# Results of batches B-4 and B-3 turned to token order by the DMA queue instead of TensorE, and one relu pair moved from VectorE to ScalarE

## The edit

Batches B-4 and B-3 take the queue's way: each is split by `split_y`, turned by `turned_out`, and finished by `add_low` and `result_turned`. Their `y_transposes` on TensorE go. In VectorE's order, `result_turned(B-4)` stands behind `attended(B1)`, and `result_turned(B3)` behind the last relus of the tail. The relu pair of `h3` for groups 2 and 3 of batch B-2 goes from VectorE to ScalarE, behind ScalarE's own pair; `split_y(B3)` takes its place on VectorE. Waits are altered to match. (B1, B2, B3 are B-1, B-2, B-3.)

```diff
 @ sync (the DMA queue)
             pipeline(sp, turn, *MAIN_LOOP)
+            turned_out(B - 4)
             store(B - 4, Q2)
+            turned_out(B3)
             store(B3, Q3)
             store(B2, Q2)
 @ gpsimd
             pipeline(pool, turn, *MAIN_LOOP)
+            add_low(B - 4)
             wait(pool, n2["cen"], B)
             middle(B1, xn[:, Q1, :])
+
+            add_low(B3)
 @ tensor
             def ctx_transposes(b):
                 wait(pe, s_ctx, b + 1)
-                wait(pe, s_out if isinstance(b, int) and b == B1 else s_y, b - 2)
+                wait(pe, s_y, b - 2)
...
                 if has(0):
                     scores(i, q, 3)
-                if isinstance(i, int) and i == B1:
-                    y_transposes(B - 4, ps_c)
...
             second_last(1, 1, h2, ps_c, s_l2)
-            y_transposes(B3, bank[2])
             pe.wait_ge(end["yn_t_dve"], 1)
...
-            pe.wait_ge(s_out, B3 + 1)
+            pe.wait_ge(s_y, B3 + 1)
 @ scalar
             def add_bo(b, bank):
                 wait(act, s_wo, b + 1)
-                if isinstance(b, int) and b >= B3:
-                    wait(act, s_ytt, b - B3 + 1)
-                else:
-                    wait(act, s_y_lo, b)
+                wait(act, s_y_lo, b)
...
             for g in range(2):
                 relu(h3[:, group(g)], group_bank((bank[3], ps_c), g), wide_bias(1, 1, g), s_h3)
+            act.wait_ge(s_l2, 2 * B2 + 2)
+            for g in (2, 3):
+                relu(h3[:, group(g)], group_bank((bank[3], ps_c), g), wide_bias(1, 1, g), end["h3_late"])
 @ vector
             def result(b, q, bank, x_m):
-                wait(dve, s_ytt, b - B + 5)
+                wait(dve, s_ytt, b - B2 + 1)
...
-                if has(-3) and not (isinstance(i, int) and i == B1):
+                if has(-3):
                     split_y(i - 3)
...
-            result(B - 4, Q2, ps_c[:, :], batch(h_all, B - 4))
             ctx_out(B1)
             attended(B1, Q1)
+            result_turned(B - 4, Q2)
             squares(1, n2, B1, ysq)
...
-            for n in range(2):
-                dve.wait_ge(s_wide[n], 16 * NG)
-            dve.wait_ge(s_wo, B3 + 1)
-            dve.wait_ge(s_l2, 2 * B2 + 2)
-            for g in (2, 3):
-                relu(h3[:, group(g)], group_bank((bank[3], ps_c), g), wide_bias(1, 1, g), end["h3_late"])
+            split_y(B3)
+            dve.wait_ge(s_wide[0], 16 * NG)
             dve.wait_ge(s_in, 2 * B)
...
-            result(B3, Q3, bank[2], batch(h_all, B3))
             for n in range(2):
                 dve.wait_ge(end["l1"], 2 * n + 2)
                 relu(h2_end[:, group(n + 2)], ...)
             for n in range(2):
                 dve.wait_ge(end["l2"], 2 * n + 2)
                 relu(h3_end[:, group(n + 2)], ...)
+            result_turned(B3, Q3)
             result(B2, Q2, bank[0], batch(h_all, B2))
```

## What the kernel has to compute

```python
h = tok_mlp(x)                                   # 16 x 1024 x 64
n = layernorm(h)
h = h + softmax(n @ n.T / sqrt(64)) @ n          # per batch
y = layernorm(h).reshape(-1, 64)
u = relu(y @ Wi.T + bi)                          # 64 -> 128
for l in range(2):
    u = relu((u @ Ws[l].T + bs[l]) + (u @ Wr[l, e].T + br[l, e]) + u)   # e: the expert of the token
out = h + (u @ Wo.T + bo)                        # 128 -> 64, in token order
```

## Where the time went without the edit

| | |
|---|---|
| time, median of 3 runs | 344.20 us (344.19 to 344.42) |
| profiled execution | 344.23 us, span 342.1 us |
| TensorE (PE) busy | 332.7 us, 97% of the span |
| VectorE (DVE) busy | 264.3 us, 77% |
| ScalarE (ACT) busy | 254.2 us, 74% |
| GpSimd (POOL) busy | 153.7 us, 45% |
| chain of waits that ended last | PE 88%, DVE 8%, ACT 1%, DMA 0% |
| last operation of an engine ends | 338.9 us into the span |

### Its profile

One profiled execution on the slowest core, in us unless ns is written; L12 is line 12 of the kernel. 1 busy time (PEld: TensorE's weight loads), 2 busy tenths in 40 slices (PEclk: granted clock), 3 DMA queues, 4 the chain that ended last, 5 costly groups with the idle time before them and its releaser, 6 DMA issues.

```text
span 342.1 us, 7276 instructions
## 1 busy us (share of the span) xinstructions
PE 332.7 (97%) x2122; PEld 139.0 (41%) x2122; DVE 264.3 (77%) x454; ACT 254.2 (74%) x495; POOL 153.7 (45%) x159
## 2 busy tenths in 40 slices
PE   6989999999999999999999999999999999999995
PEld 2424333333443434443434444434443434343553
DVE  7899958647676888787988798878888896846563
ACT  1268796668787979788787878787878787777772
POOL 4201321173645465647373737383647465613210
PEclk9999999999999999999999999999999999999998
DMA  5400230044343535454545453544454545544303
GB/s 178 146 27 3 45 81 0 2 92 136 89 117 95 122 89 145 103 131 115 131 92 154 92 153 90 145 101 130 90 152 94 152 92 144 124 131 137 86 0 92
DMA packets 76682, 35.02 MB, mean 102 GB/s; under 512 B 65686, under 2 KB 74456, under 8 KB 76536
## 3 DMA queue, kind: packets, MB, share of 16 engines
q1 hardware_dynamic: 74916, 32.13, 37.9%
q0 software_dynamic: 192, 2.25, 1.8%
q10 hardware_dynamic: 1556, 0.43, 0.5%
HBM read 2.74 MB, written 4.46 MB: 21 GB/s over the span
## 4 chain that ended last, share of the span: by engine, by line
PE 88%; DVE 8%; ACT 1%; issue 1%; DMA 0%; SPq 0%; DVEq 0%; ACTq 0%
PE ps_o L649 34%; PE ps_s L599 26%; PE ps_a L677 3%; PE ps_c L712 3%; PE ps_c L657 3%; PE ps_a L695 2%; PE ps_b L698 2%; PE ps_a L698 2%; PE ps_b L695 2%; PE ps_a L696 2%; PE ps_b L696 2%; PE ps_o L634 1%; PE ps_a L634 1%; DVE table L1104 1%; PE ps_s L787 1%
## 5 line engine op out<-in xcount | busy, mean ns | idle before, releaser
L907 ACT ACTIVATE probs<-ps_s 128x1024 f32<-128x1024 f32 x128 | 130.6, 1036 | 10.7 <-PE ps_s L599 8.3
L649 PE MATMUL ps_o<-probs,xn 128*64 128x512 f32 x512 | 118.0, 599 | 0.0
L599 PE MATMUL ps_s<-lo_hi,hi_lo 64*128 64x512 f16 x256 | 76.7, 378 | 0.0
L599 PE MATMUL ps_s<-hi_lo,lo_hi 64*128 64x512 f16 x256 | 75.8, 378 | 0.0
L505 POOL TENSOR_TENSOR lnstat<-lnstat,minus_half 128x8 f32<-128x8 f32 x31 | 60.9, 1964 | 2.4
L649 PEld LDWEIGHTS ps_o<-probs,xn 128*64 128x64 f32 x512 | 33.5, 136 | 66.7 <-issue 60.7
L1214 DVE SCALAR_TENSOR_TENSOR h_lo<-h_hi,h 128x512 f16<-128x512 f16 x56 | 46.1, 822 | 5.8
L511 POOL TENSOR_TENSOR hl<-xn,hl 128x512 f16<-128x512 f32 x16 | 18.6, 1160 | 68.2 <-DVE hl L1190 68.2
L599 PE MATMUL ps_s<-hi_lo 64*128 64x512 f16 x128 | 48.1, 376 | 0.0
L599 PE MATMUL ps_s<-lo_hi 64*128 64x512 f16 x128 | 48.1, 376 | 0.0
L1209 DVE TENSOR_SCALAR h_hi<-h 128x512 f16<-128x512 f32 x56 | 31.1, 555 | 16.4 <-ACT h L930 16.4
(11 more groups left out here) (207 smaller groups left out, 592.9 us busy)
## 6 DMA issues: line engine op xcount, KB each, us to landing
wsel<-table SPq DMA_DIRECT2D x56, 193.0 KB, 2.2
lo_hi<-hi_lo SPq DMA_DIRECT2D x32, 128.0 KB, 2.3
out_h<-y_out SPq DMA_DIRECT2D x15, 256.0 KB, 2.6
stage<-in_experts POOLq DMA_DIRECT2D x1, 2064.0 KB, 8.0
wide<-stage SPq DMA_DIRECT2D x8, 129.0 KB, 2.1
hi_lo<-hl SPq DMA_TRANSPOSE x16, 3.1
out_h<-y_out SPq DMA_DIRECT2D x4, 64.0 KB, 1.9
yn_t<-hl SPq DMA_TRANSPOSE x15, 3.1
```

Of the source, the lines that this page charges most:

```text
L599: m = pe.matmul(ps_s[:, c % 2, f * HALF:(f + 1) * HALF], keys[f][:, c * P:(c + 1) * P], queries[f][:, f * HALF:(f + 1) * HALF], start=(n = ...
L649: m = pe.matmul(ps_o[f * D:(f + 1) * D, :], xn[:, q, c * D:(c + 1) * D], probs[:, c, f * HALF:(f + 1) * HALF], start=(c == 0), stop=(c == ...
L907: act.activation(probs[:, c, :], ps_s[:, c % 2, :], ACT.Exp, scale=float(D) ** -0.5, accum_out=denom[:, q, c:c + 1]).then_inc(s_exp, 1)
```

## Measured

The edit hardly moved the run time (+0.16%).

The changed kernel takes 344.74 us (median; 344.51 to 344.97) against 344.17 us before: ratio 1.0016, 95% interval 1.0011 to 1.0022. It is slower by 0.57 us, where 0.3 us less was forecast. The profiled span went from 342.1 to 342.9 us, 0.8 us more, so some 0.3 us of time was gained outside the span.

A forecast was written before the change was run, and what follows sets the result against it. TensorE was taken to bound the kernel up to its last matmul, the stores behind it; 0.59 + 0.25 - 0.13 = 0.7 us gained, less 0.4 for the stores, gave 0.3 us less: 343.9 us, range 343.2 to 344.7.

The forecast's parts named there:

- The stores give some of this back: At the end: B-3's result starts only after VectorE's last relu, so 768 KB move together, ending 0.4 us later.
- The bunching, 0.4 us: Stores at the end: 768 KB in one stretch, 3.6 us at 215 GB/s, end 0.4 us later than before.
- TensorE's 0.7 us: TensorE's last matmul was to come about 0.7 us earlier: 0.59 + 0.25 - 0.13.
- The first transposes, of B-4: On TensorE: their 0.59 us goes in full, since no wait stands between them and the following matmuls.
- The delay that B-4's turned result was to cause on VectorE: Ahead of the sum of squares: 0.77 us in a 0.70 us gap delays the last normalisation by about 0.13 us.
- The second transposes, of B-3: On TensorE: of 0.44 us only about 0.25 is gained, as the output matmul waits for ScalarE's moved relu pair, 0.83.
- The rival named: Ahead of the sum of squares: VectorE waits, the tail shifts 1 to 1.5 us, about 345.1 us; chance of slower 0.16.

## Review

### Why the prediction was wrong

**The cause.** The prediction took 0.7 us off TensorE's path, gave 0.4 back to stores that move together, and forecast 343.9 us. Measured were 344.74, against 344.17 before. What it missed is a buffer. The staged results of batches B-3 and B-1 share one half of the output tile, so VectorE may write B-1's result only when B-3's store has landed. The change moves B-3's result behind VectorE's last relus; its store, issued at 336.17, lands 2.60 us later, and VectorE idles 2.00 us until 338.85 with its input ready at 337.07. With a tile of its own for the last result, and no other difference, the changed kernel took 343.65 us: the wait costs 1.09 us, more than the change gains. With the shared half kept, but B-3's result put ahead of those relus, it took 343.78 us, though TensorE then finished 0.70 us later. So it is the landing of that one store, and not TensorE or the bandwidth, that set the end.

**The step that failed.** It was "The stores give some of this back", where the late result of B-3 was priced by its bytes alone: 768 KB at 215 GB/s, with the last small stores in the queue behind. The prediction took it that VectorE's last results stay right behind TensorE, and didn't ask who next writes the half of the tile that this store reads. Wait and tile were in the kernel before; there the store had moved by 334.9 and the wait cost nothing. With the change it costs the 1.09 us above.

**The landing time.** The Trainium skill, "DMA: Bandwidth & Descriptors", section "Anatomy of one DMA — SWDGE (gpsimd) path", puts a DMA at about 2.0 us plus its bytes over 436 GB/s, most of the 2.0 us because the semaphore fires only when the last byte is confirmed landed; an estimate by it for 256 KB is 2.6 us. The fit is for DMAs issued from GpSimd and this one is issued from the sync engine. The trace agrees in the total, 2.60 us, but not in its parts: at the 215 GB/s or so that it shows, the bytes alone take 1.2 us, which leaves 1.4 for the rest.

**The bunching, 0.4 us.** This is what the prediction gave back because three stores, 768 KB, would move together at the end. The size was right. With the last result in its own tile, leaving out B-3's store took the time from 343.65 to 343.20 us, 0.45 less. In the changed kernel itself the transfers never run in one stretch, because the last small ones are issued only after the wait.

**TensorE's 0.7 us.** This is what the prediction took off TensorE's path: 0.59 and 0.25 for the transposes that go, less 0.13 for a delay on VectorE. The sum came out about right by luck, since the errors of its terms cancel. The last transposes start 0.75 us earlier in the trace (337.27 against 338.02), of which 0.12 is there before the change acts (at 313.60 against 313.72): 0.63.
- The first transposes, of B-4 (0.59 us), were to count in full, since no wait was seen between them and the following matmuls. Ahead of the transposes of the last context only 0.26 of it is left (322.04 against 322.42, less the 0.12), because TensorE waits there for VectorE's copy of that context. That the copy is late because VectorE was slowed beside GpSimd is argued from the overlaps. The change of this batch alone gave 343.94 us against 344.20, which agrees in size but isn't clear of no change.
- The delay that B-4's turned result was to cause on VectorE, ahead of the sum of squares (0.13), did not come: the reduction starts 0.03 us after ScalarE's squares end, before as after.
- The second transposes, of B-3, gave 0.36 us and not 0.25 (the output matmul starts at 330.22 against 330.96, less the 0.38 that was there before them, 328.61 against 328.99). The mechanism was as forecast: that matmul waits for the relu pair moved to ScalarE, and its weight load starts 0.05 us after the pair ends at 330.17. But the pair starts 0.71 us after ScalarE's first pair and not 0.83, since the two overlap by 0.12 us.

**What the sum leaves open.** 0.63 us off TensorE's path less 0.45 for the bunching is 0.18, and the spans agree: 341.8 us with a tile of its own for the last result, 342.0 before (medians). But the time fell by 0.55. The rest lies outside the profiled span, where the kernel before, and that with the change of B-4 alone, spend 2.1 to 2.2 us in every run and all kernels with the change of B-3 1.8 to 1.9. No trace shows why, and the prediction had no term for it. By the spans alone the change as it was costs 0.9 us (342.9 against 342.0, medians).

**The rival named.** The prediction's strongest way to a slower kernel was that the queue's transpose or GpSimd's add come late and VectorE waits for them ahead of the sum of squares. That did not occur: the add of B-4 (1.16 us) ran from 322.23, and its result started at 324.14, as soon as VectorE came to it.

### What to carry to other kernels

When a change makes a result later, look for the next writer of the buffer it is stored from. As the waits stand here, a store holds its buffer from the result to the landing (here 0.76 + 2.60 us), not for the time its bytes need, and a wait that cost nothing in the trace before can be the longest one after. Near the end of a kernel, results that are stored within a few microseconds of each other each want a tile of their own.

### What the runs showed of the hardware that was not expected

VectorE and GpSimd can hold each other up for most of an operation. A split of 128x512 took 1.53 us on VectorE beside a GpSimd operation that had begun 0.29 us earlier and 0.69 with GpSimd idle. The next conversion took 1.05 beside another, 0.42 alone. GpSimd's 128x8 product, which took 0.20 us at this place before, took 0.65 and ended at 318.06, just after VectorE's split did at 317.99. With the change of B-4 alone the same two VectorE operations took 1.53 and 1.06 us. Not every operation is held up: VectorE's reduction at 324.92 took 0.69 us in the midst of a GpSimd operation (324.70 to 325.80).

The Trainium skill, "SBUF — State Buffer", section "SBUF: two separate sides", says that the two share a pair of ports, which the operation that starts first holds to its end while the other is blocked; it says so of VectorE operations that run in a mode using both ports or, against a GpSimd operation that reads SBUF, have two inputs there. The split has two such inputs. The trace agrees: VectorE's 1.53 us operation ends 0.55 us after GpSimd's (317.99 against 317.44), and its 1.05 us operation 0.28 us after (319.45 against 319.17). No run here took GpSimd's operations away, so the mechanism is argued from these overlaps and not shown by a run.
